# After the last scan, all experts' weights are loaded once into the scan's memory and copied from there; the image before the last gets another pace of tiles

### Which function is being tuned?

```python
x = x + ss2d(group_norm(x))                # 256 channels, 16 states, a scan over 2304 tokens
t = x.reshape(8, 2304, 128)
t = t + attention(layer_norm(t))
u = layer_norm(t)
top_logits, top_idx = top_k(u @ Wg, 2)     # 8 experts
C = sum(one_hot(top_idx) * softmax(top_logits)[..., None], axis=-2)
h = einsum('bsd,edf->bsef', u, W1)         # F = 384
g = einsum('bsd,edf->bsef', u, W3) + b3
out = t + einsum('bse,bsef,efd->bsd', C, silu(h) * g, W2)
```

### Which lines change?

In the last pass, once the scan's state is free, SP loads the weights of all eight experts (`arena`, 128 x 8 x 1155 floats, laid over `dt_rep`, `state`, `c_rep` and `db_rep`). For the last two images DVE then copies a tile's `w_up` from there (768 columns) and ScalarE its `w_down` (387 columns), where ScalarE issued two DMAs. The bias of `g` is added by DVE in place of ScalarE (`tile_plus`), and the sums of gathered rows go from POOL to DVE (`add_up`). The pace of the image before the last is changed: 70 of its steps are spread over the attention, up to the first scatter (`SPREAD`), the rest over the scatters up to step 184. The last image's tiles stand 12 steps later (`SOONEST`).

```diff
...
 T_SCATTER_LAST = tuple(146 + k for k in range(NT)) + tuple(165 + k for k in range(NT))
 
-T_HOLD, SOONEST = T_GATHER[0] - 1, 276
-ENDED, RESUMED = 34, T_SCATTER_LAST[-1] + 2
+T_HOLD, SOONEST = T_GATHER[0] - 1, 264
+ENDED, SPREAD, RESUMED = 34, T_SCATTER_LAST[0], T_SCATTER_LAST[-1] + 8
+SLOWLY = 70
 T_END = T_SUM[-1] + STORE + 1 + SC - SOONEST
 DVE_POST, POOL_POST = 30, 19
...
     def experts(self, k):
         if self.ended:
-            own = [min(T_HOLD, T_W + 3 * (n - ENDED) // 2) + max(0, n - RESUMED) for n in (k, k + 1)]
+            own = [self.pace(n) for n in (k, k + 1)]
             return ((self.q, k + 2 * SC), *((self.p, t) for t in range(*own) if k >= ENDED), (self.j, k - SC + SOONEST))
         return (self.q, k + 2 * SC), (self.p, k + SC)
+
+    def pace(self, k):
+
+        if k < SPREAD:
+            return T_W + SLOWLY * (k - ENDED) // (SPREAD - ENDED)
+        first = T_W + SLOWLY
+        return min(T_HOLD, first + (T_HOLD - first) * (k - SPREAD) // (RESUMED - 6 - SPREAD)) + max(0, k - RESUMED)
+
+    def has_all_weights(self, m):
+
+        return self.ended and m in (self.p, self.j)
     def cell(self, c):
         if c < -NC:
...
         dt_tmp = sb("dt_tmp", [P, HV, T])
         parts = sb("parts", [P, PARTS, HV, T], BF16)
         x_stack = sb("x_stack", [32 * PARTS, 2, QD * HV, T], BF16)
-        dt_rep = sb("dt_rep", [P, XS, QD, T])
+
+        arena = sb("arena", [P, NE * (3 * F + MF)])
+        every = arena[:, :].rearrange("p (e f) -> p e f", e=NE)
+        at = [0]
+
+        def of_scan(*shape):
+
+            n = math.prod(shape)
+            piece = arena[:, at[0]:at[0] + n]
+            at[0] += n
+            if len(shape) == 2:
+                return piece.rearrange("p (a b) -> p a b", a=shape[0])
+            return piece.rearrange("p (a b c) -> p a b c", a=shape[0], b=shape[1])
+
+        dt_rep, state = of_scan(XS, QD, T), of_scan(HS, T)
+        c_rep, db_rep = of_scan(2, T), of_scan(2, T)
         b_rep = sb("b_rep", [P, T])
-        db_rep = sb("db_rep", [P, 2, T])
-        c_rep = sb("c_rep", [P, 2, T])
-        state = sb("state", [P, HS, T])
         carry = sb("carry", [P, NB])
         prod = sb("prod", [P, HS, T])
         y = sb("y", [P, HV, T])
...
         s_uload = [Sem(f"s_uload{b}", (NU + UIN - 1 - b) // UIN, 16) for b in range(UIN)]
         s_ostore = [Sem(f"s_ostore{b}", (NU + UOUT - 1 - b) // UOUT, 16) for b in range(UOUT)]
         s_ut = Sem("s_ut", NU - 2)
+        s_every, s_plus = Sem("s_every", 0), Sem("s_plus", NU, first=-NU * (B - 2))
         s_htanh, s_hidden = Sem("s_htanh", NU), Sem("s_hidden", NU)
         s_gather = [Sem(f"s_gather{b}", (NG + RG - 1 - b) // RG * 2 * TOP, 16) for b in range(RG)]
         s_accin = [Sem(f"s_accin{b}", (NG + RG - 1 - b) // RG, 16) for b in range(RG)]
...
         tile_of = {t: u for u, t in enumerate(TILE)}
         assert min(b - a for a, b in zip(TILE, TILE[1:])) >= 2
+
+        def weights_of(e, first, last):
+
+            return every[:, bass.ds(e, 1), first:last].rearrange("p o f -> p (o f)")
         def image_rows(dram, i):
             return dram[bass.ds(image_of(i), 1)].rearrange("o p f -> p (o f)")
...
                         rows = a["out"][bass.ds(image_of(m), 1)][:, 2 * P * g:2 * P * g + 2 * P, :]
                         sp.dma_start(rows.rearrange("o (k p) d -> p (o k) d", p=P), acc_in[:, g % RG]).then_inc(s_out[g % RG].sem, 16)
+            def load_weights(m):
+
+                due(sp, s_state, m, SC)
+                due(sp, s_prod, m, SC)
+                due(sp, s_carry, m, GROUPS)
+                for e in range(NE):
+                    sp.dma_start(every[:, e, :], a["w_exp"][e]).then_inc(s_every.sem, 16)
+
             def run(w, first, last):
                 for k in range(first, last):
                     c, n = divmod(k, NB)
+                    if w.ended and k == 2:
+                        load_weights(w.j)
                     if k % QD == 0:
                         repeat(w, k // QD + XS - 1)
                     if 2 <= n < 8:
...
                     pool.indirect_dma_start(rows_in, bass.IndirectOffsetOnAxis(ap=row_of[:, parity(m), k:k + 1], axis=0),
                                             big_u[:, k % NT, :], None).then_inc(s_scatter.sem, 16)
-            def experts(m, t):
+            def experts(m, t, all_weights):
                 if m is None:
                     return
                 u = tile_of.get(t - 3)
...
                         pool.indirect_dma_start(got[:, g % RG, n, x % 2, :], None, rows_out,
                                                 bass.IndirectOffsetOnAxis(ap=row_of[:, parity(m), n * NT + x:n * NT + x + 1], axis=0)
                                                 ).then_inc(s_gather[g % RG].sem, 16)
-                for g in range(NG):
+                for g in range(0 if all_weights else NG):
                     first = got[:, g % RG, 0]
                     if t == T_SUM[g]:
                         due(pool, s_gather[g % RG], m, 2 * TOP * (g // RG + 1))
...
                         act.wait_ge(*full(m, "ctx" if kind == "qT" else "ao5"))
                     evacuate(m, name, turned[:, T * g:T * g + T], o)
+            def copy_weights(m, u):
+                e = act.value_load(expert_of[0:1, parity(m), u:u + 1], min_val=0, max_val=NE - 1)
+                act.activation(w_down[:, u % WB, :], weights_of(e, 2 * F, 3 * F + MF), ACT.Copy).then_inc(s_down[u % WB].sem, 16)
+
             def weights(m, u):
                 e = act.value_load(expert_of[0:1, parity(m), u:u + 1], min_val=0, max_val=NE - 1)
                 tall = a["w_exp"][bass.ds(e, 1)].rearrange("o p f -> p (o f)")
...
                     if u >= 2:
                         due(act, s_hidden, m, u - 1)
                     act.activation(silu[:, u % 2, :], aux(f"h{u}")[:, 0:F], ACT.Tanh, scale=0.5).then_inc(s_htanh.sem, 1)
+
+            def tile_out(m, u):
+
+                v = u - LAG
+                if v >= 0:
+                    act.wait_ge(*full(m, f"g{u}"))
+                    if u < NU:
+                        due(act, s_plus, m, u + 1)
+                    if v >= UOUT:
+                        due(act, s_ostore[v % UOUT], m, v // UOUT)
+                    act.activation(u_out[:, v % UOUT, :], aux(f"g{u}")[:, F:F + P], ACT.Copy,
+                                   scale=u_in[:, v % UIN, D:D + 1]).then_inc(frees(f"g{u}"), 1)
+                if u + WA < NU:
+                    act.wait_ge(*full(m, f"g{u}"))
+                    copy_weights(m, u + WA)
             def tile_down(m, u):
                 name = f"g{u}"
...
                     due(act, s_top, m, 1)
                     act.activation(gw[:, 0, :], gw[:, 0, :], ACT.Exp).then_inc(s_topexp.sem, 1)
-            def experts(m, t):
+            def experts(m, t, all_weights):
                 if m is None:
                     return
                 for u in range(WA):
...
                         if u == 0:
                             due(act, s_sorted, m, 2)
                             act.sem_inc(s_sp.sem, 1)
-                        weights(m, u)
+                        if u == 0 and all_weights:
+                            act.wait_ge(s_every.sem, 16 * NE)
+                        if all_weights:
+                            copy_weights(m, u)
+                        else:
+                            weights(m, u)
                 for u in range(2):
                     if t == T_TILE - 2 + u:
                         evacuate(m, f"T{u}", u_t[:, u % UT, :], aux(f"T{u}")[:, 0:P])
                 if t - 1 in tile_of:
                     tile_up(m, tile_of[t - 1])
                 if t - 2 in tile_of:
-                    tile_down(m, tile_of[t - 2])
+                    if all_weights:
+                        tile_out(m, tile_of[t - 2])
+                    else:
+                        tile_down(m, tile_of[t - 2])
             def run(w, first, last):
                 table[0] = None
...
                     place_last(m)
                     assert count[1] == DVE_POST, count
-            def experts(m, t):
+            def add_up(m, t):
+                for g in range(NG):
+                    first = got[:, g % RG, 0]
+                    if t == T_SUM[g]:
+                        due(dve, s_gather[g % RG], m, 2 * TOP * (g // RG + 1))
+                        dve.tensor_tensor(first, first, got[:, g % RG, 1], ALU.add).then_inc(s_sum.sem, 1)
+                    if t == T_SUM[g] + 1:
+                        due(dve, s_sum, m, 2 * g + 1)
+                        due(dve, s_accin[g % RG], m, g // RG + 1)
+                        dve.tensor_tensor(acc_in[:, g % RG], acc_in[:, g % RG], first, ALU.add).then_inc(s_sum.sem, 1)
+
+            def copy_weights(m, u):
+                if u == 0:
+                    due(dve, s_sorted, m, 2)
+                    dve.wait_ge(s_every.sem, 16 * NE)
+                    dve.wait_ge(*read(m - 1, f"g{NU + LAG - 1}"))
```

(30 more changed lines are left out.)

### Where does the old version spend its time?

How to read it: one execution, slowest core, us unless ns; L and a number is a source line. 1 busy time by engine, 2 the same in 40 slices (tenths; PEclk the granted TensorE clock), 3 DMA queues, 4 the chain that set the end, 5 groups by cost and what they waited for, 6 DMA issues and landing times.

```text
span 3930.2 us, 68984 instructions
## 1 busy us (share of the span) xinstructions
PE 3143.1 (80%) x17390; PEld 2004.2 (51%) x17390; DVE 2983.5 (76%) x5234; ACT 2550.2 (65%) x6158; POOL 2907.8 (74%) x3055
## 2 busy tenths in 40 slices
PE   5687888778889887989889887988889888777282
PEld 3233354335556555655556555655556455567272
DVE  3698989988898888878887888878888789722110
ACT  3355677557867776676867776676767676667151
POOL 1465767686769886888868886888868887966655
PEclk9788899789989999999999998999989898989686
DMA  3965656465869586886878687886879587867473
GB/s 88 212 146 136 152 128 161 120 161 139 219 180 261 148 220 182 235 209 177 220 191 237 152 219 184 229 214 170 222 193 253 143 220 181 242 189 233 122 231 110
DMA packets 420323, 730.02 MB, mean 186 GB/s; under 512 B 56203, under 2 KB 313814, under 8 KB 417750
## 3 DMA queue, kind: packets, MB, share of 16 engines
q1 hardware_dynamic: 302422, 484.13, 49.8%
q10 hardware_dynamic: 99072, 203.47, 17.0%
q0 software_dynamic: 18432, 37.93, 3.6%
HBM read 596.93 MB, written 100.07 MB: 177 GB/s over the span
## 4 chain that ended last, share of the span: by engine, by line
POOL 24%; PE 21%; issue 21%; DVE 15%; ACT 11%; DMA 4%; ACTq 2%; SPq 1%; POOLq 1%; DVEq 0%; PEldq 0%
POOL prod L690 10%; DVE state L1574 6%; PE ps_conv L893 5%; PE ps_main L959 4%; POOL rows_in L790 4%; DVE ps_x L1561 3%; POOL hidden L802 3%; DMA dt_rep<-dt_dram 3%; POOL got L813 3%; PE ps_g L1077 2%; ACT dt_rep L1198 2%; PE ps_g L1084 2%; PE ps_y L973 2%; PE ps_h L1065 2%; ACT big_u L1330 1%
## 5 line engine op out<-in xcount | busy, mean ns | idle before, releaser
L690 POOL TENSOR_TENSOR prod<-state,c_rep 128x384 f32<-128x384 f32 x1536 | 1532.6, 1007 | 607.2 <-DVE state L1574 589.3
L1574 DVE TENSOR_TENSOR_SCAN state<-dt_rep,carry,ps_x 128x384 f32<-128x384 f32 x1280 | 1284.6, 1004 | 0.0
L1561 DVE TENSOR_TENSOR ps_x<-ps_x,db_rep 128x384 f32<-128x384 f32 x1536 | 852.1, 555 | 247.3 <-PE ps_x L907 231.6
L1198 ACT ACTIVATE dt_rep<-dt_rep,vecs 128x384 f32<-128x384 f32 x1536 | 918.0, 615 | 148.6 <-DMA dt_rep<-dt_dram 88.5
L907 PE MATMUL ps_x<-x_stack,copy 96*128 96x384 bf16 x1536 | 534.9, 350 | 313.9 <-DVE state L1574 311.9
L893 PE MATMUL ps_conv<-gx,w_conv 128*128 128x384 f32 x1728 | 688.6, 506 | 7.8 <-DVE parts L1591 4.6
L907 PEld LDWEIGHTS ps_x<-x_stack,copy 96*128 96x128 bf16 x1536 | 153.7, 100 | 682.8 <-DVE state L1574 496.2
L1382 ACT ACTIVATE g_sb<-ps_g,w_down 128x128 f32<-128x128 f32 x1032 | 304.1, 371 | 226.6 <-PE ps_g L1084 223.2
L1791 DVE SCALAR_TENSOR_TENSOR silu<-silu,ps_h 128x384 f32<-128x384 f32 x344 | 185.8, 540 | 327.6 <-ACT silu L1373 326.7
L802 POOL TENSOR_TENSOR hidden<-g_sb,silu 128x384 f32<-128x384 f32 x344 | 343.8, 999 | 97.8 <-ACT u_out L1388 84.2
L1065 PE MATMUL ps_h<-u_t,w_up 128*128 128x128 f32 x2064 | 325.1, 297 | 113.4 <-DVE silu L1791 91.6
(11 more groups left out here) (256 smaller groups left out, 4952.8 us busy)
## 6 DMA issues: line engine op xcount, KB each, us to landing
dt_rep<-dt_dram SPq DMA_DIRECT2D x384, 768.0 KB
w_up<-in_w_exp ACTq DMA_DIRECT2D x344, 384.0 KB
w_down<-in_w_exp ACTq DMA_DIRECT2D x344, 193.5 KB
x_stack<-parts SPq DMA_DIRECT2D x576, 48.0 KB
u_in<-rows_in SPq DMA_DIRECT2D x344, 64.5 KB
rows_out<-u_out SPq DMA_DIRECT2D x344, 64.0 KB
dt_dram<-dt SPq DMA_DIRECT2D x192, 96.0 KB
qv<-in_x SPq DMA_DIRECT2D x48, 192.0 KB
```

The lines of the kernel that those rows point to most:

```text
L690: pool.tensor_tensor(prod[:, k % HS, :], state[:, k % HS, :], c_rep[:, c % 2, :], ALU.mult).then_inc(s_prod.sem, 1)
L1198: act.activation(dt_rep[:, g % XS, q, :], dt_rep[:, g % XS, q, :], ACT.Exp, scale=decay_rate).then_inc(s_decay.sem, 1)
L1561: dve.tensor_tensor(x_n, x_n, db_rep[:, c % 2, :], ALU.mult).then_inc(s_inflow.sem, 1)
L1574: dve.tensor_tensor_scan(state[:, k % HS, :], dt_rep[:, g % XS, q, :], ps_x[k % XB][:, 0:T], init, ALU.mult, ALU.add).then_inc(s_state.sem, 1)
```

### How fast was the old version?

| what | value |
| --- | --- |
| median of three runs | 3926.63 us |
| the profiled execution's own time | 3932.03 us |
| its span in the profile | 3930.2 us |
| PE busy | 3143.1 us (80%) |
| DVE busy | 2983.5 us (76%) |
| ACT busy | 2550.2 us (65%) |
| POOL busy | 2907.8 us (74%) |
| last product of the scan starts | 3429.6 us |
| scatters of the last image on the chain | 3657 to 3706 us |
| chain that ended last: POOL, PE, issue, DVE, ACT | 24%, 21%, 21%, 15%, 11% |

### What was expected?

The change was taken to act only in the last 500 us, with TensorE becoming the limit of the last tiles. Gains of 10 + 24 + 14 = 48 us gave 3879 us; the prediction was 3877 us, range 3840 to 3910.

### Faster or slower?

Change in run time: -0.19%.

The kernel after takes 3914.87 us, the median of 20 runs (3909.06 to 3926.15 us), against 3925.14 us before (20 runs, 3915.14 to 3927.64 us). The ratio is 0.9981 with a 95% interval of 0.9974 to 0.9988: faster by 0.19%. That is 7.5 us between the means (5 to 10 us by the interval) and 10.3 us between the medians, of the 48 us that the prediction's sum promised (3879 us by the sum, 3877 us in its last line, range 3840 to 3910). The profiled execution took 3910.53 us and its span is 3908.7 us; the profile before has a span of 3930.2 us. Single runs of either kernel differ by more than the change moves, so the two spans can't be subtracted.

What follows compares the result with a forecast made beforehand.

Steps and rivals of the forecast that it cites:

- the pace of the tiles: Last image's 43 tiles: ScalarE relieved, nearly idle DVE takes the rest, TensorE becomes the limit; gain 24 us.
- the price of the load: Loading all weights once, 4.7 MB, starts before the tiles need it and costs nothing by itself.
- The 130 us: Last image's stretch: 43 tiles at 3.0 us with TensorE as the limit, 130 us for 154.
- The hole: Scatters, TensorE idle: some 30 tiles move in, scatters grow about 50 us, attention 160 for 220; net gain 10 us.
- The end: Last gathers: sums and waiting leave POOL's path, as DVE does them while next gathers are issued; gain 14 us.
- The feared way: Attention stays at 220 us, scatters grow 50 us, DVE copies keep tiles at 3.6 us; about 3963 us; slower 0.06.

### Why was the prediction wrong?

The forecast was 3877 us (3840 to 3910) from three gains that sum to 48 us: 10 us from filling the idle scatters with tiles, 24 us from a faster pace of the last tiles, 14 us at the end, with the load of the weights free of charge. The kernel takes 3914.87 us, a ratio of 0.9981 to the one before. The direction was right, two of the gains came about as forecast, and two steps failed: the pace of the tiles and the price of the load.

- **Main cause: the tiles slowed from 2.84 us to 3.18 us each.** The step that failed said that ScalarE would be relieved, that VectorE was nearly idle there and could take the bias additions, and that TensorE would then be the limit at 3.0 us a tile, 130 us in place of 154. It counted the work of each engine and not the order of it. With the bias on VectorE, ScalarE's `u_out` waits for the bias, the bias stands behind VectorE's silu, the silu waits for ScalarE's tanh, and the tanh stands behind `u_out` of the tile before. This ring takes 3.18 us (0.66 + 0.43 + 0.16 + 0.51 + 0.48 + 0.94 from start to start, with ScalarE's copy of `w_down` as one link), whatever the engines have to spare. The last 43 tiles took 156.4 us where 154.9 us had been needed before. With the bias alone put back on ScalarE, and all copies kept, the pace was 2.84 us again, the last tiles took 144.8 us, the scatters with 30 tiles among them 88.0 us in place of 98.5 us, and the kernel took 3888.9 us, ratio 0.9898 [0.9881, 0.9914]. That the bias on VectorE costs this is shown by that run; that it costs it by just this ring is read from the timeline, where a second way, from `u_out` through TensorE's products and the bias back to `u_out`, is estimated at 3.00 us and stands close behind.
- **Why the ring shows as no change in that stretch.** Before, the 42 distances between the last tiles' products on GpSimd (silu by g) summed to 144.4 us, 25 us more than 42 times 2.84 us; after, to 141.5 us, 8 us more than 42 times 3.18 us. So the stretch has some 17 us less of disturbances, and the ring took about 14 us of that back (42 times 0.34 us). The remaining 3 us and more were lost ahead of the first product, which came 14.0 us behind the last scatter in place of 9.5 us. How the 17 us divide between the weight loads that are gone and the sums that left GpSimd was not taken apart in full; the sums of the image before the last alone put back on GpSimd cost 6.2 us in this stretch, 3.3 us of it ahead of the first product.
- **A term left out: the way to the first product.** The 130 us counted 43 tiles and nothing ahead of them. With the bias back on ScalarE the distances of the products did sum to 129.5 us, but the first product came 14.3 us behind the scatters, so the stretch was 144.8 us. GpSimd's order has eleven gathers of 1.25 us there, where the kernel before had seven gathers and one sum: the change places the last image's tiles 12 steps later. With the old places and the old pace of the image before the last, seven gathers stood there and the first product came after 8.8 us.
- **The load is not free.** The step that failed said that 4.7 MB, started before the tiles need them, cost nothing. No copy waited for them; others did. The rows of the tiles still running come through the same DMA engines from the same issuing queue, TensorE waited 8.47 us for them, and the way from the last product of the scan to the attention grew from 31.0 to 41.6 us. With the weights of one expert loaded in place of eight (a kernel whose outputs are wrong for the last two images) it was 31.9 us, the rest behind the scan did not move by more than 1.3 us in any stretch, and the time was 3907.64 us, ratio 0.9949 [0.9928, 0.9969]. Whether the place in SP's queue or the shared bandwidth (up to 423 GB/s) makes the wait was not tried apart. The page "DMA: Bandwidth & Descriptors" of the Trainium skill (section "Issuing engines are not separate DMA queues") says that DMAs of all issuing engines run on the same 16 DMA engines and interleave; no run here shows what another issuing engine would have done.
- **The hole was filled about as forecast.** The forecast counted the attention from the end of the scan and put it at 160 us in place of 220. From the last product of the scan to the first scatter the kernel took 180.6 us, before 226.7 us: 46.1 us won and not 60, of which the load's delay took 10.7. The scatters were put at 100 to 110 us and took 98.5, 48.9 us more than before (50 forecast). Without the load's delay the net gain is 7.8 us for 10 forecast; with it, a loss of 2.8 us. At the same pace of tiles it is larger: with the bias on ScalarE, attention and scatters together take 225.4 us from the attention's first step on, where the kernel before needs 245.3 us. With the old pace of the image before the last and the old places of the last image's tiles, and all else of the change, the kernel took 3935.71 us, ratio 1.0027 [1.0016, 1.0038]: this part of the change carries the gain.
- **The end held.** 14 us were forecast for the sums of gathered rows that leave GpSimd, and 14.9 us came.
- **Two misses made up most of the 38 us** between forecast and result. With the bias back on ScalarE the stretches behind the scan were 23.3 us shorter, and with one expert loaded 10.8 us. With both they summed to 451.2 us, 48.4 us below the kernel before, which is the forecast's 48 us; the time was 3883.27 us, ratio 0.9888 [0.987, 0.9906]. Its outputs are wrong for the last two images too, so the fastest of the kernels that keep the outputs is the one with only the bias back on ScalarE, 3888.9 us. That the stretches come to the forecast's 48 us is partly luck: the last tiles won 10 us and not 24, for the way to the first product that was left out, and the attention with the scatters won 22 us and not 10.
- **The feared way came in one part, for another reason.** The slow case had the attention bound by its own chain at 220 us; its stretch shrank by 56.7 us. It also had the last tiles stay at 3.6 us each because VectorE's copies hold up GpSimd. They did stay there (156.4 us for 43), but by the ring and the later first product. The page "SBUF — State Buffer" of the Trainium skill (section "SBUF: two separate sides") says that such an fp32 copy within SBUF and a GpSimd operation exclude each other for a whole instruction. The trace agrees in single places, where a copy of `w_up` took 1.68 us beside GpSimd's work and not 0.55 us, and a scatter 1.32 us beside two copies and not 0.96 us. But the 42 copies of the last tiles averaged 582 ns and the 36 gathers beside them 987 ns (963 ns before), about 1 us lost on either engine.

### What carries over to other kernels?

Before work moves from a full engine to an idle one, follow the waits from tile to tile through both engines' program orders and sum the ring, start to start: a result handed back to the first engine can close a ring that is longer than any engine's work. Here it took 3.18 us a tile where the work of the busiest engine, TensorE, was about 2.6 us. A bulk load is not free because its own readers have time; ask which small transfers are still under way beside it. And where runs differ by more than a change moves, account by stretches from an event behind the noisy part.

### What did the runs show of the hardware?

- The part behind the scan repeats within about 1 to 3 us where the kernels are alike (the end, from the last product on GpSimd, was 53.6 to 53.8 us in six profiles), while the end of the scan, whose code works the same in all, lay between 3419.5 and 3436.9 us. The cause was not looked for.
- VectorE's copy of 128x768 fp32 within SBUF takes 0.55 us, 1.4 elements per nanosecond and partition, and stretches to 1.68 us beside GpSimd's gathers and products. Beside the last tiles it averaged 582 ns, and 683 ns where the sums of the image before the last ran on GpSimd too:

```profile
3715.94 1.68 DVE L1870 COPY w_up<-arena 128x768 f32 x1 [0.25 <-issue]
...
3719.57 0.55 DVE L1870 COPY w_up<-arena 128x768 f32 x1
```

- The same sum of 128x256 fp32 takes 0.73 us on GpSimd before and 0.42 us on VectorE after. Its move shortened the end less by this than by running beside the gathers' issue.
- A gather or scatter of 128 rows occupies GpSimd for 1.25 us from start to start (0.95 us and 0.30 us of issue). Single ones were stretched beside VectorE's copies, to 1.32 us at most of 0.95; on average a gather took 987 ns beside the tiles and 954 ns at the end:

```profile
3865.31 0.94 POOL L853 DMA_INDIRECT got<-rows_out,row_of  x1 [0.30 <-issue]
3866.56 0.94 POOL L853 DMA_INDIRECT got<-rows_out,row_of  x1 [0.30 <-DVE acc_in L1861]
3867.81 0.95 POOL L853 DMA_INDIRECT got<-rows_out,row_of  x1 [0.30 <-issue]
```
